# Causal attention: the matmul behind each diagonal maximum is issued twice into the same PSUM bank

### What is the reference?

```python
residual = hidden_states
h = _rmsnorm(hidden_states, ln1_w)
...
q = _apply_rope(q, cos, sin)
k = _apply_rope(k, cos, sin)
...
scores = jnp.einsum('bqhd,bkhd->bhqk', q, k) / np.sqrt(HD).astype(np.float32)
causal = jnp.tril(jnp.ones((s, s), dtype=bool))
scores = jnp.where(causal[None, None], scores, jnp.finfo(scores.dtype).min)
attn = jax.nn.softmax(scores, axis=-1)
ctx = jnp.einsum('bhqk,bkhd->bqhd', attn, v).reshape(b, s, H * HD)
```

### Which lines change?

In every top event whose key chunk holds the diagonal, the same matmul, with the same operands, is issued before the one that raises `full`. Both have `start=True`, so the second writes the same values over those of the first. The waits, the reductions and the order of the events stay as they are.

```diff
--- before.py
+++ after.py
@@ -1471,6 +1471,9 @@
                     if t == c * TPC and m == 0 and j == 0:
                         pe.wait_ge(picked, max(PICKS[PICK_OF[c, n] + 1], PICKS[PICK_OF[c, -1] + 1]))
                     w, rows = top_width(t, m), slice(j * Q4, (j + 1) * Q4)
+                    if m == c:
+                        nc.tensor.matmul(bank[:, 0:w], qall[rows, n, t * P:(t + 1) * P], k[rows, m * CH:m * CH + w],
+                                         start=True, stop=True)
                     nc.tensor.matmul(bank[:, 0:w], qall[rows, n, t * P:(t + 1) * P], k[rows, m * CH:m * CH + w],
                                      start=True, stop=True).then_inc(full, 1)
                 elif what == "turn":
```

### What does the profiler show before the change?

The page is one execution under the profiler, slowest core; times in us unless marked ns, Lnnn a source line. Parts: engine busy times, 40 slices in busy tenths (PEclk is TensorE's granted clock), DMA queues, the critical chain, the costliest instruction groups (busy, mean ns, idle before and its releaser), DMA issues. The chain is left out here.

```text
span 2481.0 us, 34308 instructions
## 1 busy us (share of the span) xinstructions
PE 2101.6 (85%) x13387; PEld 886.0 (36%) x13387; DVE 1699.7 (69%) x2471; ACT 1194.2 (48%) x1532; POOL 467.6 (19%) x238
## 2 busy tenths in 40 slices
PE   4899974449898988999989999897788889988797
PEld 2565643323333333333333333332322222223565
DVE  7454339767768677686776767677677787772666
ACT  1333201156656565565655656554344655665322
POOL 2000000013324152342324324112500000000111
PEclk8899856669999999999999999998656777787799
DMA  1000000000000000000000000001000000000000
GB/s 48 1 1 1 1 10 0 35 1 1 1 1 1 1 1 1 1 1 1 1 1 1 1 1 1 1 1 47 1 1 1 1 1 1 1 1 1 21 25 23
DMA packets 11367, 14.86 MB, mean 6 GB/s; under 512 B 2288, under 2 KB 9072, under 8 KB 10832
## 3 DMA queue, kind: packets, MB, share of 16 engines
q1 hardware_dynamic: 11216, 12.78, 1.6%
HBM read 11.73 MB, written 1.05 MB: 5 GB/s over the span
## 5 line engine op out<-in xcount | busy, mean ns | idle before, releaser
L1138 DVE TENSOR_TENSOR ca_acc<-ca_acc,ca_prob 128x1024 f32<-128x1024 f32 x480 | 660.5, 1376 | 90.4 <-ACT ca_prob L1096 54.6
L1096 ACT ACTIVATE ca_prob<-ps,ca_shift 128x1024 f32<-128x1024 f32 x512 | 543.2, 1111 | 225.0 <-PE ps L1033 208.1
L1043 PE MATMUL ps<-ca_prob,ca_v 128*64 128x512 f32 x2048 | 508.0, 618 | 0.0
L1625 ACT ACTIVATE gq_prob<-ps 128x1024 f32<-128x1024 f32 (+3 forms) x320 | 272.8, 896 | 196.3 <-PE ps L1596 122.3
L1025 PE MATMUL ps<-ca_qhh,ca_kT 128*128 128x512 f16 x1024 | 278.2, 394 | 21.6 <-ACT ca_prob L1096 18.8
L1529 DVE TENSOR_REDUCE gq_part<-ps 128x1 f32<-128x512 f32 x384 | 242.1, 684 | 63.3 <-PE ps L1474 62.4
L1474 PE MATMUL ps<-gq_k,gq_qall 32*128 32x512 f16 (+3 forms) x640 | 206.8, 443 | 44.6 <-DVE gq_part L1529 21.4
L1043 PEld LDWEIGHTS ps<-ca_prob,ca_v 128*64 128x64 f32 x2048 | 127.7, 140 | 271.0 <-issue 262.4
L1004 POOL TENSOR_TENSOR ca_rnorm<-ca_norm,ca_minus_half 128x16 f32<-128x16 f32 x32 | 99.5, 3108 | 619.7 <-DVE ca_norm L961 619.7
L1616 PE MATMUL ps<-gq_prob,gq_v 128*32 128x512 f32 (+3 forms) x1280 | 199.0, 704 | 0.2
L1158 POOL TENSOR_TENSOR x<-x,ca_yw 128x512 f32<-128x512 f32 x32 | 69.0, 2158 | 557.1 <-DVE ca_yw L1124 557.1
(11 more groups left out here) (285 smaller groups left out, 2815.5 us busy)
## 6 DMA issues: line engine op xcount, KB each, us to landing
mx_wgu<-in_mx_wgu SPq DMA_DIRECT2D x8, 256.0 KB, 2.6
ca_prob<-in_ca_w SPq DMA_DIRECT2D x1, 1536.0 KB, 6.0
x<-in_x SPq DMA_DIRECT2D x4, 256.0 KB, 3.5
gq_cos<-in_gq_cos SPq DMA_DIRECT2D x1, 1024.0 KB, 4.9
gq_sin<-in_gq_sin SPq DMA_DIRECT2D x1, 1024.0 KB, 6.9
mx_wd<-in_mx_wd SPq DMA_DIRECT2D x8, 128.0 KB, 2.4
out<-x SPq DMA_DIRECT2D x4, 256.0 KB, 2.3
qf_w<-in_qf_w SPq DMA_DIRECT2D x1, 560.0 KB, 3.7
```

The lines of the kernel that those rows point to most:

```text
L1043: last = nc.tensor.matmul(psO[c % 2][j * DH:(j + 1) * DH, :], v[n % 2][:, kt, j * DH:(j + 1) * DH], prob[:, G % RING, j, :], start=(kt == ...
L1096: nc.scalar.activation(prob[:, G % RING, :, :], psS[G % 2], ACT.Exp, bias=shift[:, 0:1], scale=1.0 / (K_UP * Q_UP)).then_inc(probs, 1)
L1138: nc.vector.tensor_tensor(a, a, prob[:, G % RING, :, :], ALU.add).then_inc(added, 1)
L1625: nc.scalar.activation(prob[:, S % HELD, :, a:CH], psS[S % 2][:, :, a:CH], ACT.Exp, scale=SC).then_inc(probs, 1)
```

### How long did it take before?

| what | value |
|---|---|
| median of 3 runs | 2476.22 us (2464.91 to 2491.49) |
| profiled execution, its time / its span | 2482.82 us / 2481.0 us |
| PE busy, whole span | 2101.6 us (85%) |
| VectorE busy | 1699.7 us (69%) |
| ScalarE busy | 1194.2 us (48%) |
| top matmuls (line 1474) | 640, 206.8 us |
| granted TensorE clock, whole span | 0.86 |

### What did the forecast say?

No engine alone was taken to bound the causal stage, about 1780 to 2260 us. Added array time of +15 us and a higher clock of -17 us summed to -2 us, giving 2474 us, range 2442 to 2508.

### Faster or slower?

Slower: a run takes 0.6% more time than it did.

The changed kernel takes 2500.15 us (median of 20 runs, 2488.62 to 2511.09) against 2488.66 us before (20 runs, 2464.91 to 2494.89): a ratio of 1.006, 95% interval 1.0036 to 1.0085, so it is slower by about 0.006 x 2489 = 15 us (the two means, 2485.16 and 2500.17 us, give the same; the medians are 11.5 us apart). The profiled execution took 2509.28 us, near the top of its range, and its span is 26.5 us longer than the one of before, with a mean granted clock of 0.855 against 0.860. That pair of profiles therefore holds more than the change.

What follows compares the result with a forecast made beforehand.

Steps and rivals of the forecast that it cites:

- Half hides, and a part of the rest shows, 15 us: Causal stage: of 49 us added array time about half hides beside other matmuls; the remainder partly lengthens the stage, +15 us.
- The granted clock will rise, above all in the first 100 us, and give back 17 us: Causal stage: copies fill PE gaps, so the granted clock rises somewhat, mostly in its first 100 us; -17 us.
- The 13 us that should come back there: First 100 us of the causal stage: time comes down halfway to VectorE's busy 73.4 us, returning 13 us.
- The strongest rival named: Causal stage: clock stays, every copy delays VectorE's signal, 35 of 49 us show, 2511 us; slower by over 1% had 0.26.

### Why was the prediction wrong?

The prediction named +15 us for added array time and -17 us for a higher clock, and so a small gain of 2 us; the kernel became slower by 0.6%, about 15 us. It lies inside the stated range of 2442 to 2508 us and inside the likeliest class, within 1%, but on the other side of no change. Run times move with the mean granted clock: 28 runs of the unchanged kernel lie on a line of 1.94 us per 0.001 of clock. "At the same clock" means the distance from that line.

- The main cause: the 81,920 added columns take time on the PE in a stage in which VectorE, the engine that reads each product, waits for the PE again and again. At the same clock the change costs 16.1 us in one comparison and 17.3 us in another; the same 256 extra matmuls and weight loads with 32 columns each cost 1.0 us. So about 16 of the 17 us are columns, and the instructions themselves are nearly free. A stretch that ran at 0.50 with 16 full copies and without any shows the same price: 55.6 against 54.6 us, 0.19 ns per column. VectorE's idle time before the diagonal readers grew from 30.3 to 50.0 us with full copies, and was 31.3 us with the narrow ones.
- "Half hides, and a part of the rest shows, 15 us": this term was right in size (16.1 and 17.3 us at the same clock), partly by luck: how much hides was a guess in two steps, which no row gave. It came from a column cost of 0.60 ns (the means of matmuls of 128 and of 512 columns, 264 and 494 ns), 49 us of array time in all, of which 17.3 us showed, 0.21 ns per column. Three copies showed 59.7 us, 0.24 ns per column: what followed did not hide better than the first copy.
- "The granted clock will rise, above all in the first 100 us, and give back 17 us": this is the step that failed. That stretch had a clock of 0.50 and 0.53 before and 0.50 and 0.50 after, in two profiles of the changed kernel, and the whole stage 0.73 and 0.70. The 13 us that should come back there did not: from the first to the fifth addition of the maxima the kernel took 115.2 us instead of 107.6. Over whole runs the change gave back nothing either: its mean clock was 0.860 in the first comparison, where the time of the kernel before fits a clock of about 0.860 too, and 0.857 against 0.862 in the second, which cost 9 us more. The argument was that the copies fill gaps of the PE; one copy was not enough to raise the clock. With three it rose: in the first 100 us to 0.59 with three copies of the tops, to 0.63 with these in half of the groups, and to 0.62 with three copies of score matmuls, one profile each, against 0.50 to 0.53 with none, one or narrow copies. But the columns then cost 59.7, 31.6 and 44.4 us at the same clock, and the whole kernels remained slower by 2.2%, 1.7% and 1.3%.
- The strongest rival named was +35 us, that every copy delays VectorE's signal and little hides. The mechanism was right: in one event at 1.2 GHz VectorE's read comes 0.43 us after the first matmul instead of 0.32, later by about 128 columns. Its size was twice too large; that VectorE often still has another bank to read would explain it, but was not measured. The place before the signal is not the whole story either: the same columns as three copies of score matmuls, whose signal goes to ScalarE, cost 74% as much at the same clock.
- The base moved too. The forecast of 2474 us started from a median of 2476 us of three runs; twenty runs of the same kernel had 2489 us. Of the 26 us between the forecast and the result, 12 are that.

What stays open: whether the missing quarter with copied scores is the place ahead of VectorE or only how well these copies run beside matmuls on other rows; and whether copies, narrow ones too, lower the mean clock (three narrow copies of 32 columns: 0.856 to 0.859 in every run and 0.8% more raw time; the kernel before: 0.861 to 0.871 beside them, and 0.855 to 0.871 over all 28 runs). Copies placed behind the signal, into an unread part of the same bank, were not tried, because the PE would write a bank that VectorE reads.

### What carries over to other kernels?

Extra matmuls meant to keep the array busy were paid here by the column, 0.2 ns each, in a stage in which another engine often waits for the PE. Work out that price first, and count a higher clock as income only after a run has shown it. At the same clock 256 added matmuls of 32 columns cost 1.0 us, so the price of a dummy matmul was its width; what such matmuls do to the clock has to be measured as well. When run times move with the granted clock, look at both the raw time and the time at the same clock. The raw time is what the change costs, and the other tells how much of it is work: by raw ratios alone, three narrow copies (1.008) seemed to cost over a third of three full ones (1.022), and 2.0 against 59.7 us at the same clock.

### What did the runs show of the hardware?

- Execution time of one and the same program goes with its mean granted clock: 28 runs lie within about 1.2 us (one standard deviation) of a line of 1.94 us per 0.001 of clock, from 2463 us at 0.871 to 2494 us at 0.855. In the profiles, one stretch without any copies is granted 0.82 in one kernel and 0.50 in another, 42.8 against 54.6 us. Almost all of the spread that looks like noise goes with this clock.
- A PE that the profile calls 90% busy was granted the lower level nearly all the time (90.54 of 100 us busy, clock 0.52). Three copies of the tops and of the score matmuls brought the clock of that stretch to 0.59 and 0.62 at 92.67 and 90.09 us busy, so the busy share does not tell the clock.
- The Trainium skill, page "TensorE: Matmul & The Clock Gate", section "A second HAM failure mode: psum-queue depth-cycling", describes a PE that goes through PSUM banks in turn, idles for short moments between groups and so moves back and forth between its clock levels. This kernel has that form: three banks in turn, the PE idle for 23.1 us before its 448 widest matmuls into them, and windows with a clock from 0.50 to 0.83 in one stage. That the banks are the cause here is not shown; no run changed their number.
- Three copies of scores had a mean clock of 0.874 (0.871 to 0.879), against 0.867 (0.861 to 0.871) in the eleven runs of the kernel before beside them: more columns can raise the clock, but here by less than they cost. Three full copies of the tops had 0.869, within the spread of those eleven.
